# Another order for the steps of five engines in a transformer kernel

**Profiler page.** The page is one execution under the profiler, slowest core; times in us unless marked ns, Lnnn a source line. Parts: engine busy times, 40 slices in busy tenths (PEclk is TensorE's granted clock), DMA queues, the critical chain, the costliest instruction groups (busy, mean ns, idle before and its releaser), DMA issues.

```text
span 546.1 us, 9951 instructions
## 1 busy us (share of the span) xinstructions
PE 469.8 (86%) x3352; PEld 347.4 (64%) x3352; DVE 333.6 (61%) x1037; ACT 218.0 (40%) x522; POOL 145.1 (27%) x197
## 2 busy tenths in 40 slices
...
GB/s 204 144 146 2 201 38 114 79 74 2 38 114 2 2 0 70 89 2 2 152 7 1 1 4 5 2 2 7 1 1 2 7 2 1 1 8 1 6 2 6
...
## 3 DMA queue, kind: packets, MB, share of 16 engines
...
## 4 chain that ended last, share of the span: by engine, by line
PE 69%; DVE 10%; issue 5%; ACT 3%; POOL 1%; DVEq 0%; ACTq 0%; POOLq 0%
PE pY L767 10%; PE pG L490 9%; PE pM L517 9%; PE pS L490 7%; PE pM L490 7%; PE pU L490 7%; PE pA L490 4%; PE pA L619 2%; PE pM L550 2%; PE pY L490 2%; PE pS L640 1%; PE pT L692 1%; PE pT L702 1%; DVE hid L1255 1%; DVE gb L1247 1%
## 5 line engine op out<-in xcount | busy, mean ns | idle before, releaser
L517 PE MATMUL pM<-xs,wp 128*128 128x332 f32 x112 | 67.9, 762 | 17.6 <-DMA xs<-in_x 17.2
L993 ACT ACTIVATE th<-pG 114x336 f32<-114x336 f32 x96 | 43.1, 449 | 75.1 <-PE pG L490 74.0
L1247 DVE SCALAR_TENSOR_TENSOR gb<-th,pG 114x336 f32<-114x336 f32 x96 | 48.0, 500 | 30.3 <-ACT th L993 29.6
L767 PE MATMUL pY<-hid,w2s 114*128 114x336 f32 x192 | 62.0, 460 | 0.7 <-DVE hid L1255 0.7
L1255 DVE TENSOR_TENSOR hid<-gb,pU 114x336 f32<-114x336 f32 x96 | 48.0, 500 | 20.5 <-PE pU L490 13.3
L517 PEld LDWEIGHTS pM<-xs,wp 128*128 128x128 f32 x112 | 27.6, 257 | 44.2 <-issue 44.0
L490 PE MATMUL pG<-xt,wh 128*114 128x336 f32 x96 | 44.0, 459 | 5.9 <-DVE gb L1247 3.5
L490 PE MATMUL pU<-xt,wh 128*114 128x336 f32 x96 | 42.3, 441 | 5.5 <-DVE hid L1255 5.5
L767 PEld LDWEIGHTS pY<-hid,w2s 114*128 114x128 f32 x192 | 35.9, 197 | 14.4 <-issue 1.9
...
L1049 DVE TENSOR_REDUCE nm<-pS 83x8 f32<-83x664 f32 x32 | 26.9, 842 | 16.7 <-PE pS L490 16.5
L490 PE MATMUL pA<-ex,v 128*32 128x84 f32 x768 | 33.5, 289 | 3.1 <-ACT avt L809 1.9
...
## 6 DMA issues: line engine op xcount, KB each, us to landing
...
```

Source lines behind the costliest of these rows:

```text
L517: last = nc.tensor.matmul(pM[:, 0:G * NB], wp[:, k].rearrange("p a c -> p (a c)"), xs[:, :, 2 * k:2 * k + SW * (NB - 1) + 1:SW], start=k == 0,
L767: last = nc.tensor.matmul(pY[:, 0:GT], w2s[:, p, i, :], hid[:, k % 6, :], start=i == 0, stop=i == 2)
L993: nc.scalar.activation(th[:, :], pG[0:HT_ROWS, 0:GT], ACT.Tanh, scale=0.5).then_inc(th_done, 1)
L1247: V.scalar_tensor_tensor(gb[:, k % 3, :], th[:, :], 1.0, pG[0:HT_ROWS, 0:GT], ALU.add, ALU.mult).then_inc(gb_done, 1)
```

**Old kernel.**

| what | before |
|---|---|
| time, median of 3 (lowest, highest) | 556.98 us (556.5, 557.13) |
| the profiled execution's own time, its span | 547.99 us, 546.1 us |
| mean granted TensorE clock in it | 0.809 of full speed |
| TensorE matmuls busy | 469.8 us, 86% of the span |
| VectorE busy | 333.6 us, 61% |
| ScalarE busy | 218.0 us, 40% |
| GpSimd busy | 145.1 us, 27% |
| chain that ended last | TensorE 69%, VectorE 10%, issue 5%, ScalarE 3% |

**Computes.**

```python
h = gelu(unfold(x) @ weight + bias)                      # 32 images, 82 patches, 64 channels
h = concatenate([cls_tok, h])
# attention 1: 8 heads of 8, mixed with a softmax over relative positions
attn = (1 - g) * softmax(q @ k.T * scale) + g * softmax(rel @ Wpos.T + bpos)
h = h + ((attn / attn.sum(-1)) @ v) @ Wproj.T + bproj
# attention 2: 4 query heads and 2 key heads of 16, rotary positions, causal
h = h + x_norm + (softmax(where(causal, q @ k.T / 4, -1e30)) @ v) @ wo.T
# experts: 8 of width 170, all computed, the two best of each token weighted in
for e in range(8):
    out = out + weights[:, e:e+1] * ((silu(f @ w1[e].T) * (f @ w3[e].T)) @ w2[e].T)
h = h + x + out
```

**Change tried.** Nothing is added or taken away: every engine has the same steps, and in the lists of TensorE, ScalarE, VectorE and GpSimd some of them trade places with near neighbours; SyncE's list stays. Examples are below. On TensorE single matmul steps of attention, patches and experts change places (`mt1.0.2` comes before `s1.0.3.1`, `av2.0.0` before `s2.0.2`, `up.0.11` before `patch.5.3`, `xt1.7` behind `up.4.4`); on VectorE the preparation of the large expert weights (`weights.0.2`) comes before `mt1.0.0` rather than behind `mt1.0.1`; `ln2.1` comes before `mx1.2.0`.

```diff
 TENSOR_ORDER
-tokens.1 mt1.0.1 st1.0.1.0 st1.0.1.1 av1.0.0 s1.0.2.0 s1.0.2.1 av1.0.1 xt1.1 s1.0.3.0 s1.0.3.1 mt1.0.2 values1.1
+tokens.1 mt1.0.1 st1.0.1.0 st1.0.1.1 av1.0.0 s1.0.2.0 s1.0.2.1 av1.0.1 xt1.1 s1.0.3.0 mt1.0.2 s1.0.3.1 values1.1
...
-s2.0.2 av2.0.0 queries.2.2 mt2.0.1 queries.2.3 mt2.0.2 s2.0.3 yt1.1 st2.0.1 position.2 mt2.0.3 st2.0.2 s1.2.0.0
+av2.0.0 queries.2.2 s2.0.2 mt2.0.1 queries.2.3 mt2.0.2 s2.0.3 yt1.1 st2.0.1 position.2 mt2.0.3 st2.0.2 s1.2.0.0
...
-av2.1.0 tokens.4 up.0.10 s2.1.3 s1.3.0.0 av2.1.1 s1.3.0.1 st2.1.2 patch.5.0 patch.5.1 mt2.1.3 patch.5.2 st2.1.3
-patch.5.3 up.0.11 av2.1.2 s1.3.1.0 av2.1.3 s1.3.1.1 xt2.2 yt2.1 down.0.3 proj2a.1 mt1.3.0 s1.3.2.0 proj2b.1 mt1.3.1
+av2.1.0 tokens.4 up.0.10 s2.1.3 av2.1.1 s1.3.0.0 s1.3.0.1 st2.1.2 patch.5.0 patch.5.1 mt2.1.3 patch.5.2 st2.1.3
+up.0.11 patch.5.3 av2.1.2 s1.3.1.0 av2.1.3 s1.3.1.1 xt2.2 yt2.1 down.0.3 proj2a.1 mt1.3.0 s1.3.2.0 proj2b.1 mt1.3.1
...
-st1.6.2.1 up.4.2 wb.4.1 gate.4.5 mt1.6.3 xt1.7 up.4.3 rst.5.0 rst.5.1 wb.4.2 up.4.4 rst.5.2 gate.4.6 down.4.0 up.4.5
+st1.6.2.1 up.4.2 wb.4.1 gate.4.5 mt1.6.3 up.4.3 rst.5.0 rst.5.1 wb.4.2 up.4.4 xt1.7 rst.5.2 gate.4.6 down.4.0 up.4.5
...
-up.6.11 logits.7 gate.7.0 down.6.3 sum.6 up.7.0 gate.7.1 up.7.1 gate.7.2 wtt.7 up.7.2 wb.7.0 gate.7.3 wb.7.1 up.7.3
-gate.7.4 up.7.4 wb.7.2 gate.7.5 wb.7.3 up.7.5 gate.7.6 down.7.0 gate.7.7 up.7.6 up.7.7 gate.7.8 down.7.1 gate.7.9
+gate.7.0 up.6.11 logits.7 down.6.3 sum.6 up.7.0 gate.7.1 up.7.1 gate.7.2 wtt.7 up.7.2 wb.7.0 gate.7.3 wb.7.1 up.7.3
+gate.7.4 wb.7.2 up.7.4 gate.7.5 wb.7.3 up.7.5 gate.7.6 down.7.0 gate.7.7 up.7.6 up.7.7 gate.7.8 down.7.1 gate.7.9
 VECTOR_ORDER
-ln1.0 weights.0.0 queries.0.0 queries.0.1 queries.0.2 queries.0.3 s1.0.0 weights.0.1 mx1.0.0 s1.0.1 mt1.0.0 mx1.0.1
-ln1.1 mt1.0.1 weights.0.2 s1.0.2 mx1.0.2 s1.0.3 mt1.0.2 mx1.0.3 mt1.0.3 queries.1.0 queries.1.1 queries.1.2
+ln1.0 weights.0.0 queries.0.0 queries.0.1 queries.0.2 queries.0.3 s1.0.0 weights.0.1 mx1.0.0 s1.0.1 weights.0.2
+mt1.0.0 mx1.0.1 ln1.1 mt1.0.1 s1.0.2 mx1.0.2 s1.0.3 mt1.0.2 mx1.0.3 mt1.0.3 queries.1.0 queries.1.1 queries.1.2
...
-mx1.2.0 s1.2.1 ln2.1 mx1.2.1 mt1.2.0 proj2b.0 s1.2.2 ln1.3 mt1.2.1 mx1.2.2 rms.0 mt1.2.2 p2a.1 logits.0 gated.0.0
+ln2.1 mx1.2.0 s1.2.1 mx1.2.1 mt1.2.0 proj2b.0 s1.2.2 ln1.3 mt1.2.1 mx1.2.2 rms.0 mt1.2.2 p2a.1 logits.0 gated.0.0
...
 SCALAR_ORDER
-wb.4.1 st1.6.2 rst.5.0 wb.4.2 rst.5.1 rst.5.2 tile.4.6 spread_k.5 tile.4.7 xt1.7 st1.6.3 wb.4.3 tile.4.8 queries.7.0
+wb.4.1 st1.6.2 rst.5.0 wb.4.2 rst.5.1 xt1.7 rst.5.2 tile.4.6 spread_k.5 tile.4.7 st1.6.3 wb.4.3 tile.4.8 queries.7.0
...
 GPSIMD_ORDER
-ln2.1 proj2b.0 ln2_out.1 ln1.3 rms.0 residual2.0 rms_out.0 ln1_out.3 rope.1 rope_low.1 router.0 gather.0.1
-position.3 ln2.2 ln2_out.2 ln1.4 gather.0.2 proj2b.1 rms.1 rms_out.1 rope.2 rope_low.2 ln1_out.4 router.1
+ln2.1 ln2_out.1 proj2b.0 ln1.3 rms.0 residual2.0 rms_out.0 ln1_out.3 rope.1 rope_low.1 router.0 gather.0.1
+position.3 ln1.4 ln2.2 ln2_out.2 gather.0.2 proj2b.1 rms.1 rms_out.1 rope.2 rope_low.2 ln1_out.4 router.1
```

More of the change, by code:

```diff
@@ L71 @@
 rst.0.1 rst.0.2 av1.1.2 st1.1.3.0 st1.1.3.1 s2.0.0 values1.2 s2.0.1 mt2.0.0 queries.2.0 queries.2.1 st2.0.0 av1.1.3
-s2.0.2 av2.0.0 queries.2.2 mt2.0.1 queries.2.3 mt2.0.2 s2.0.3 yt1.1 st2.0.1 position.2 mt2.0.3 st2.0.2 s1.2.0.0
+av2.0.0 queries.2.2 s2.0.2 mt2.0.1 queries.2.3 mt2.0.2 s2.0.3 yt1.1 st2.0.1 position.2 mt2.0.3 st2.0.2 s1.2.0.0
 av2.0.1 st2.0.3 av2.0.2 s1.2.0.1 av2.0.3 proj1a.1 yt2.0 proj1b.1 s1.2.1.0 proj2a.0 s1.2.1.1 tokens.3 s1.2.2.0
-s1.2.2.1 mt1.2.0 proj2b.0 mt1.2.1 patch.4.0 st1.2.0.0 st1.2.0.1 patch.4.1 patch.4.2 patch.4.3 mt1.2.2 st1.2.1.0
-xt2.1 p2a.1 av1.2.0 st1.2.1.1 xt3.0 st1.2.2.0 gate.0.0 logits.0 up.0.0 p2b.1 gate.0.1 st1.2.2.1 av1.2.1 gate.0.2
-up.0.1 av1.2.2 s1.2.3.0 xt1.3 s1.2.3.1 gate.0.3 rst.1.0 up.0.2 wtt.0 gate.0.4 values1.3 wb.0.0 mt1.2.3 up.0.3
+s1.2.2.1 mt1.2.0 proj2b.0 mt1.2.1 patch.4.0 st1.2.0.0 st1.2.0.1 patch.4.1 patch.4.2 patch.4.3 st1.2.1.0 mt1.2.2
+xt2.1 st1.2.1.1 p2a.1 av1.2.0 xt3.0 st1.2.2.0 gate.0.0 logits.0 up.0.0 p2b.1 gate.0.1 st1.2.2.1 av1.2.1 gate.0.2
+up.0.1 av1.2.2 s1.2.3.0 xt1.3 gate.0.3 rst.1.0 s1.2.3.1 up.0.2 wtt.0 gate.0.4 values1.3 wb.0.0 mt1.2.3 up.0.3
 gate.0.5 rst.1.1 st1.2.3.0 wb.0.1 gate.0.6 rst.1.2 st1.2.3.1 gate.0.7 wb.0.2 up.0.4 queries.3.0 av1.2.3 up.0.5
-s2.1.0 gate.0.8 yt1.2 s2.1.1 mt2.1.0 down.0.0 up.0.6 s2.1.2 gate.0.9 queries.3.1 wb.0.3 queries.3.2 up.0.7 mt2.1.1
+s2.1.0 gate.0.8 yt1.2 s2.1.1 mt2.1.0 down.0.0 up.0.6 gate.0.9 queries.3.1 queries.3.2 wb.0.3 s2.1.2 up.0.7 mt2.1.1
 position.3 st2.1.0 gate.0.10 up.0.8 down.0.1 queries.3.3 proj1a.2 mt2.1.2 st2.1.1 up.0.9 gate.0.11 proj1b.2 down.0.2
-av2.1.0 tokens.4 up.0.10 s2.1.3 s1.3.0.0 av2.1.1 s1.3.0.1 st2.1.2 patch.5.0 patch.5.1 mt2.1.3 patch.5.2 st2.1.3
-patch.5.3 up.0.11 av2.1.2 s1.3.1.0 av2.1.3 s1.3.1.1 xt2.2 yt2.1 down.0.3 proj2a.1 mt1.3.0 s1.3.2.0 proj2b.1 mt1.3.1
+av2.1.0 tokens.4 up.0.10 s2.1.3 av2.1.1 s1.3.0.0 s1.3.0.1 st2.1.2 patch.5.0 patch.5.1 mt2.1.3 patch.5.2 st2.1.3
+up.0.11 patch.5.3 av2.1.2 s1.3.1.0 av2.1.3 s1.3.1.1 xt2.2 yt2.1 down.0.3 proj2a.1 mt1.3.0 s1.3.2.0 proj2b.1 mt1.3.1
 s1.3.2.1 p2a.2 sum.0 st1.3.0.0 st1.3.0.1 mt1.3.2 p2b.2 st1.3.1.0 av1.3.0 st1.3.1.1 xt3.1 st1.3.2.0 gate.1.0 logits.1
@@ L85 @@
 av2.2.0 st1.3.3.1 gate.1.6 up.1.5 down.1.0 queries.4.0 gate.1.7 up.1.6 down.1.1 s2.2.2 gate.1.8 up.1.7 wb.1.3
-mt2.2.1 s2.2.3 values1.4 up.1.8 gate.1.9 queries.4.1 av1.3.3 st2.2.1 up.1.9 gate.1.10 mt2.2.2 yt1.3 up.1.10
-position.4 av2.2.1 st2.2.2 queries.4.2 mt2.2.3 queries.4.3 down.1.2 gate.1.11 st2.2.3 proj1a.3 s1.4.0.0 av2.2.2
+mt2.2.1 s2.2.3 values1.4 up.1.8 gate.1.9 queries.4.1 av1.3.3 st2.2.1 up.1.9 mt2.2.2 gate.1.10 yt1.3 up.1.10
+position.4 av2.2.1 st2.2.2 queries.4.2 gate.1.11 queries.4.3 mt2.2.3 down.1.2 st2.2.3 proj1a.3 s1.4.0.0 av2.2.2
 proj1b.3 av2.2.3 s1.4.0.1 tokens.5 yt2.2 s1.4.1.0 s1.4.1.1 mt1.4.0 proj2a.2 s1.4.2.0 proj2b.2 s1.4.2.1 patch.6.0
@@ L94 @@
 queries.5.2 gate.2.10 s2.3.2 position.5 queries.5.3 st2.3.0 mt2.3.1 proj1a.4 gate.2.11 s2.3.3 proj1b.4 av2.3.0
-st2.3.1 tokens.6 mt2.3.2 s1.5.0.0 s1.5.0.1 st2.3.2 mt2.3.3 up.2.10 patch.7.0 patch.7.1 av2.3.1 s1.5.1.0 av2.3.2
+st2.3.1 tokens.6 mt2.3.2 s1.5.0.0 mt2.3.3 s1.5.0.1 st2.3.2 up.2.10 patch.7.0 patch.7.1 av2.3.1 s1.5.1.0 av2.3.2
 s1.5.1.1 st2.3.3 up.2.11 patch.7.2 mt1.5.0 patch.7.3 av2.3.3 st1.5.0.0 yt2.3 down.2.3 xt2.4 st1.5.0.1 proj2a.3
-mt1.5.1 s1.5.2.0 proj2b.3 s1.5.2.1 sum.2 p2a.4 st1.5.1.0 st1.5.1.1 mt1.5.2 xt1.6 av1.5.0 p2b.4 st1.5.2.0 xt3.3
+s1.5.2.0 proj2b.3 mt1.5.1 s1.5.2.1 sum.2 p2a.4 st1.5.1.0 st1.5.1.1 mt1.5.2 xt1.6 av1.5.0 p2b.4 st1.5.2.0 xt3.3
@@ L98 @@
 st1.5.2.1 gate.3.0 logits.3 up.3.0 av1.5.1 gate.3.1 s1.5.3.0 av1.5.2 rst.4.0 rst.4.1 up.3.1 rst.4.2 s1.5.3.1
[L99 to L102, removed]
@@ L103 @@
-s1.6.1.0 st2.4.3 proj1a.5 s1.6.1.1 av2.4.2 proj1b.5 up.3.11 st1.6.0.0 av2.4.3 st1.6.0.1 yt2.4 down.3.3 proj2a.4
+gate.3.2 s2.4.0 values1.6 mt1.5.3 gate.3.3 s2.4.1 up.3.2 st1.5.3.0 st1.5.3.1 gate.3.4 wtt.3 mt2.4.0 s2.4.2 wb.3.0
+queries.6.0 up.3.3 gate.3.5 queries.6.1 mt2.4.1 up.3.4 st2.4.0 down.3.0 queries.6.2 av2.4.0 st2.4.1 up.3.5 mt2.4.2
+gate.3.6 queries.6.3 wb.3.1 av2.4.1 st2.4.2 up.3.6 wb.3.2 gate.3.7 av1.5.3 s1.6.0.0 s1.6.0.1 gate.3.8 s2.4.3 up.3.7
+down.3.1 gate.3.9 up.3.8 yt1.5 wb.3.3 mt2.4.3 position.6 gate.3.10 up.3.9 down.3.2 gate.3.11 up.3.10 mt1.6.0
@@ L104 @@
+s1.6.1.0 st2.4.3 proj1a.5 s1.6.1.1 av2.4.2 proj1b.5 av2.4.3 up.3.11 st1.6.0.0 st1.6.0.1 yt2.4 down.3.3 proj2a.4
 proj2b.4 tokens.7 mt1.6.1 st1.6.1.0 st1.6.1.1 sum.3 xt2.5 s1.6.2.0 s1.6.2.1 xt3.4 av1.6.0 gate.4.0 logits.4 up.4.0
-av1.6.1 p2a.5 gate.4.1 s1.6.3.0 mt1.6.2 s1.6.3.1 gate.4.2 gate.4.3 wtt.4 p2b.5 up.4.1 wb.4.0 gate.4.4 st1.6.2.0
-st1.6.2.1 up.4.2 wb.4.1 gate.4.5 mt1.6.3 xt1.7 up.4.3 rst.5.0 rst.5.1 wb.4.2 up.4.4 rst.5.2 gate.4.6 down.4.0 up.4.5
+av1.6.1 gate.4.1 p2a.5 s1.6.3.0 mt1.6.2 s1.6.3.1 gate.4.2 gate.4.3 wtt.4 p2b.5 up.4.1 wb.4.0 gate.4.4 st1.6.2.0
@@ L107 @@
+st1.6.2.1 up.4.2 wb.4.1 gate.4.5 mt1.6.3 up.4.3 rst.5.0 rst.5.1 wb.4.2 up.4.4 xt1.7 rst.5.2 gate.4.6 down.4.0 up.4.5
 gate.4.7 s2.5.0 st1.6.3.0 st1.6.3.1 up.4.6 wb.4.3 s2.5.1 gate.4.8 queries.7.0 up.4.7 mt2.5.0 s2.5.2 down.4.1
-gate.4.9 up.4.8 queries.7.1 av1.6.2 queries.7.2 gate.4.10 mt2.5.1 st2.5.0 down.4.2 mt2.5.2 queries.7.3 up.4.9
+gate.4.9 up.4.8 queries.7.1 av1.6.2 queries.7.2 gate.4.10 mt2.5.1 st2.5.0 down.4.2 queries.7.3 mt2.5.2 up.4.9
 st2.5.1 gate.4.11 av2.5.0 st2.5.2 s1.7.0.0 av2.5.1 s1.7.0.1 s2.5.3 up.4.10 av2.5.2 s1.7.1.0 av1.6.3 s1.7.1.1
@@ L110 @@
 values1.7 up.4.11 mt2.5.3 yt1.6 st2.5.3 position.7 av2.5.3 s1.7.2.0 s1.7.2.1 yt2.5 down.4.3 mt1.7.0 proj2a.5 mt1.7.1
-proj2b.5 st1.7.0.0 st1.7.0.1 sum.4 proj1a.6 st1.7.1.0 st1.7.1.1 mt1.7.2 proj1b.6 av1.7.0 st1.7.2.0 xt3.5 st1.7.2.1
+proj2b.5 st1.7.0.0 st1.7.0.1 sum.4 st1.7.1.0 proj1a.6 st1.7.1.1 mt1.7.2 proj1b.6 av1.7.0 st1.7.2.0 xt3.5 st1.7.2.1
 gate.5.0 logits.5 s1.7.3.0 s1.7.3.1 av1.7.1 up.5.0 gate.5.1 mt1.7.3 av1.7.2 st1.7.3.0 xt2.6 st1.7.3.1 gate.5.2 p2a.6
```

(58 more changed lines are left out.)

14 lines of the change are left out of this document (7 added, 7 removed).

**After the run.** Change in run time: +0.84%.

| what | before | after |
|---|---|---|
| time, median of 20 (lowest, highest) | 553.91 us (545.93, 557.4) | 556.87 us (550.04, 561.2) |
| ratio to before, 95% interval | | 1.0084 (1.0043 to 1.0125) |
| profiled execution, its span | 547.99 us, 546.1 us | 556.7 us, 554.8 us |
| mean granted TensorE clock in it | 0.809 | 0.784 |
| TensorE busy; span less busy | 469.8 us; 76.3 us | 480.5 us; 74.3 us |

The kernel came out slower: the medians differ by 2.96 us, 0.5%, and the ratio, which leaves out executions more than 1.5% above the fastest of their kernel, says 0.8%. The unchanged kernel run beside itself comes out at 1.0045 (1.0000 to 1.0090), with medians of 553.84 and 550.35 us, 3.49 us apart.

A forecast was written before the change was run, and what follows sets the result against it. TensorE was taken to bound the kernel, with only its waits and granted clock open to change. The sum was 557.0 - 3 + 0.5, about 554.5 us, between 549 and 560 us.

The forecast's parts named there:

- Swaps of neighbours take a tenth of 28 us of idle time, net, about 3 us: All chunks, 80 to 480 us: swaps remove some TensorE waits and make others; a net tenth gives about 3 us.
- The last expert chunk keeps nearly its order, so the tail gives nothing: End of the kernel: the last expert chunk's order hardly changes, so no time is won there.
- The weight preparation: VectorE, from 57.8 to 62.0 us into a 10.03 us wait: frees about 4 us there, some 0.3 us on the path.
- + 0.5 us: Last term of the whole-kernel sum 557.0 - 3 + 0.5, adding 0.5 us to the forecast time.
- The way named to the other side: Steps waiting on late neighbours hold all behind; clock re-prices busy time; ten 0.4 us waits give 561 us; slower: chance 0.28.

**Why the prediction was wrong.**

The forecast was 554.5 us and faster with a chance of 0.5; the kernel became slower, 556.87 us against 553.91 us by the medians, ratio 1.0084 (1.0043 to 1.0125). That 556.87 us lies within the forecast range of 549 to 560 us was no merit: the unchanged kernel alone spread from 543.92 to 558.11 us. The sum also started from 557.0 us, the median of three executions; twenty gave 553.91 us, so its 554.5 us was no gain over the kernel before as it was then measured.

**The main cause** is one step: VectorE's `hidden.5.10` was put behind `yt2.6` and `gated.5.11`, while TensorE's list still asks for `up.5.11` right after `yt2.6`. `hidden.5.10` multiplies an expert tile out of PSUM bank pU, and `up.5.11` may take that bank only when it is done. It now stands behind VectorE's `yt2.6`, which itself waits for TensorE's transposes. So TensorE stands idle for 1.34 us where it had gone on at once, and its first expert matmuls of the next chunk come 1.18 us later (11.36 us behind `yt2.6`, 10.18 us with the step put back). With this step alone moved the kernel before took 556.33 us (beside 551.79 us, ratio 1.0132, 1.0039 to 1.0226); with it alone put back the kernel after took 551.26 us (1.0031, 0.9984 to 1.0077). The unchanged kernel beside itself gave 1.0045 (1.0000 to 1.0090), so neither run proves it alone; all executions put on one line of span against clock give the step 1.4 to 2.5 us, against standard errors of 0.3 to 0.7 us.

**"Swaps of neighbours take a tenth of 28 us of idle time, net, about 3 us" was the step that failed.** The tenth had no row behind it, and the loss that one swap can make was not in the sum. All other swaps together, with `hidden.5.10` and the two TensorE swaps near the end put back, took 550.24 us beside 551.79 us (ratio 1.0039, 0.9994 to 1.0084) and 0.4 us less at an equal clock, which is within the error: no 3 us are seen. Against that stand the 1.4 to 2.5 us of the one step and some 0.6 to 1.8 us of the two TensorE swaps. In the two traces TensorE's idle time did fall, from 76.3 to 74.3 us, but its busy time for the same matmuls rose by 10.7 us, with the clock at 0.784 instead of 0.809. Most of that pair's difference was the draw of the two executions: a second trace of the unchanged kernel had 478.8 us busy, 75.3 us idle and a span of 554.1 us.

**"The last expert chunk keeps nearly its order, so the tail gives nothing" failed with it.** The count of swaps was taken for their weight: the costly ones lie in the last 80 us, `hidden.5.10` ahead of the last expert chunk and the two TensorE swaps at its start and within it. The swaps behind 150 us alone took 556.54 us (ratio 1.0083), as much as all of them; those up to 150 us took 551.77 us (1.0053, hardly off the unchanged kernel beside itself).

**The weight preparation** was sized rightly: some 0.3 us on the path were forecast, 0.47 us are seen in the trace with it alone moved, and its time (552.39 us, ratio 1.0017) shows nothing. But the sum has + 0.5 us where this gain would be - 0.3 us, and nothing is said for the 0.5 us; it is too small to matter.

**The way named to the other side** had the mechanism, a step that waits and holds all behind it, re-priced by the clock. It was sized as ten waits of 0.4 us; one wait of 1.34 us was found. The re-pricing is not shown: the mean clock of the kernels with `hidden.5.10` late was 0.792 to 0.799, of those with it early 0.799 to 0.806, but two sets of the unchanged kernel differ as much (0.800 and 0.806). Why a given execution drops to half clock at a given step stays open.
